# A vision tower with an expert LSTM: first masks spread by TensorE, routing tables turned inside the first eight steps, output bias as a 128-row product in every body

## What was changed

- The masks of steps 0 to 3 no longer come back from DRAM. As soon as the one-hot choices are there, TensorE turns the 16 columns of tile 0, ScalarE copies 64 of their positions as fp16, and 16 matmuls with a matrix that picks one row each (`pick`) spread them over 128 partitions of PSUM, from where `early_input` masks the input.
- Only the tables of the first 512 tokens are turned before the recurrence. Those of the other three windows are turned by TensorE in steps 2, 4 and 6 and copied by ScalarE in steps 2 to 7, and stored by DMA after that.
- The 12 and 12 matmuls on the hidden state of step 0, which is zero, are gone.
- The bias is no longer computed ahead and added. One matmul for each body, of 128 rows (16 of them filled, the rest zero), starts the accumulation of the output; it stands in the fourth step of the body (in the eighth step for the first).
- `weights_low`: five experts instead of three ahead of the copies of q and v in the last round, one ahead of the score sum, one ahead of each stream's head combination, and none after the routing (four before). `weights_high(6, 2)` stands after the first exps.
- Three memsets and the making of `pick` are on GpSimd.
- `EARLY` is 4, and `bo2` has 128 rows.

```diff
+        spare = mix[:, :, :].rearrange("p e n -> p (e n)")[0:16, sum(sizes.values()) + EXPERTS * GATES:].bitcast(F16)
+        pick = spare[:, 0:16 * P].rearrange("k (n m) -> k n m", n=16)
+        early = spare[:, 16 * P:16 * P + EARLY * PATCHES]
+        spread = quads[1][:, 2:4, :].rearrange("p j (n c) -> p (j n) c", c=EARLY * PATCHES)
...
+            sp.wait_ge(S["bias_cleared"], 1)
...
-            sp.dma_start(bo2[:, :], out_b).then_inc(S["w_out_in"], 16)
+            sp.dma_start(bo2[0:2 * EXPERTS, :], out_b).then_inc(S["w_out_in"], 16)
...
             store_routing(0)
-            store_routing(1)
-            sp.wait_ge(pair["scr_stored"][0], 32)
-            for half in range(2):
-                load_masks(half, half)
+            sp.wait_ge(pair["c_stored"][0], 16)
             for half in range(2):
                 load_weights(half, half)
-            store_routing(2)
-            store_routing(3)
-            for z in range(STREAMS):
-                sp.wait_ge(pair["scr_stored"][z], 32 * ROUNDS)
+            sp.wait_ge(pair["m_stored"][0], 16)
...
+            def turn_routing(n, bank):
+
+                for t in range(ROW_TILES):
+                    m = pe.transpose(tiles(1, bank)[t][0:4 * EXPERTS, :], ck[:, n * ROW_TILES + t, :], ident)
+                m.then_inc(pair["ck_tr"][n % STREAMS], 1)
+
+            warm_up(1, 0, 3)
+            pe.wait_ge(S["hot_ready"], 1)
+            pe.transpose(tiles(1, 0)[0][0:16, :], ck[:, 0, 16:32], ident).then_inc(S["hot_tr"], 1)
+            pe.wait_ge(S["pick_ready"], 1)
+            pe.wait_ge(S["early_ready"], 1)
+            for n in range(16):
+                m = pe.matmul(spread[:, n, :], pick[:, n, :], early, start=True, stop=True)
+            m.then_inc(S["spread_ready"], 1)
             pe.wait_ge(S["ck_ready"], 1)
-            for n in range(NSUPER):
-                z, bank = n % STREAMS, 2 + n // STREAMS
-                for t in range(ROW_TILES):
-                    m = pe.transpose(tiles(z, bank)[t][0:4 * EXPERTS, :], ck[:, n * ROW_TILES + t, :], ident)
-                m.then_inc(pair["ck_tr"][z], 1)
-
-            pe.wait_ge(S["ones_ready"], 4 + 1)
-            for n in range(NSUPER):
-                pe.wait_ge(pair["ckT_ready"][n % STREAMS], n // STREAMS + 1)
-                for t in range(ROW_TILES):
-                    at = (n * ROW_TILES + t) * P
-                    m = pe.matmul(bias_bank[n][:, t * P:(t + 1) * P], ckT[0:2 * EXPERTS, at:at + P], bo2[:, :],
-                                  start=True, stop=True)
-                m.then_inc(S["bias_psum"], 1)
+            turn_routing(0, 1)
...
+                if alone:
+                    m.then_inc(pair["gates_ready"][g], 1)
...
 
             pe.wait_ge(S["zeroed"], 1)
             for g in range(2):
                 pe.wait_ge(pair["mixed"][g], 1)
-            for z in range(STREAMS):
-                pe.wait_ge(pair["ckT_ready"][z], ROUNDS)
-            from_inputs(0, 0, 0)
-            from_inputs(1, 0, 0)
-            from_hidden(0, 0, 0)
+            from_inputs(0, 0, 0, alone=True)
+            from_inputs(1, 0, 0, alone=True)
+
+            def output_bias(t):
+
+                if t < 2:
+                    pe.wait_ge(pair["ckT_ready"][t], ROUNDS)
+                    pe.wait_ge(pair["maskT_ready"][t], ROUNDS)
+                else:
+                    pe.wait_ge(S["y_ready"], t - 1)
+                pe.matmul(y_bank[t % 2], ckT_all[:, t * P:(t + 1) * P], bo2[:, :], start=True, stop=False)
 
             def output(t, e):
...
-                if e == 0:
-                    if t < 2:
-                        pe.wait_ge(S["bias_added"], NSUPER)
-                    else:
-                        pe.wait_ge(S["y_ready"], t - 1)
...
-                              start=e == 0, stop=e == EXPERTS - 1)
+                              start=False, stop=e == EXPERTS - 1)
...
                 t, u, par, end = s // UNROLL, s % UNROLL, s % 2, s == IMAGES - 1
                 if not end:
                     from_inputs(0, s + 1, 1 - par, (0, 1))
-                from_hidden(1, s, par)
+                if s > 0:
+                    from_hidden(1, s, par)
                 if not end:
                     from_inputs(0, s + 1, 1 - par, (2,))
-                if s == 0:
-                    pe.wait_ge(S["bias_added"], 2)
                 turn(0, s)
+                if s in (2, 4, 6):
+                    if s == 6:
+                        pe.wait_ge(pair["ckT_ready"][1], 1)
+                        pe.wait_ge(pair["maskT_ready"][1], 1)
+                    turn_routing(s // 2, 2 + s // 2 % 2)
+                if s == UNROLL - 1:
+                    output_bias(0)
                 if t > 0:
                     output(t - 1, u)
+                    if u == 3:
+                        output_bias(t)
                 if not end:
                     from_inputs(1, s + 1, 1 - par)
                     from_hidden(0, s + 1, 1 - par, (0,))
+                if s == 0:
+                    pe.wait_ge(pair["maskT_ready"][0], 1)
                 turn(1, s)
...
-                    if w == 0 and not last:
-                        embedding(0, i + 1)
+                    if w == 0:
+                        if last:
+                            weights_high(6, 2)
+                        else:
...
+            act.wait_ge(S["hot_tr"], 1)
+            act.activation(early, quads[1][0:16, 0, 0:EARLY * PATCHES], ACT.Copy, scale=2.0).then_inc(S["early_ready"], 1)
+
+            def copy_weights(n, bank):
+                act.wait_ge(pair["ck_tr"][n % STREAMS], n // STREAMS + 1)
+                act.activation(ckT[:, n * SUPER:(n + 1) * SUPER], quads[1][0:32, bank, :], ACT.Copy
+                               ).then_inc(pair["ckT_ready"][n % STREAMS], 1)
+
+            def copy_masks(n, bank):
+                act.activation(maskT[0:32, n * SUPER:(n + 1) * SUPER], quads[1][0:32, bank, :], ACT.Copy, scale=2.0
+                               ).then_inc(pair["maskT_ready"][n % STREAMS], 1)
+
+            act.wait_ge(S["ckT_cleared"], 1)
+            copy_weights(0, 1)
...
+                if s == 0:
+                    copy_masks(0, 1)
...
+                if s in (2, 4, 6):
+                    copy_weights(s // 2, 2 + s // 2 % 2)
+                if s in (3, 5, 7):
+                    copy_masks(s // 2, 2 + s // 2 % 2)
...
-                    weights_low(0, 3)
+                    weights_low(0, 5)
...
+                if last:
+                    weights_low(5, 1)
...
-                    weights_low(3, 1)
+                    weights_low(6, 1)
                 for z in range(STREAMS):
                     heads, own = head_parts(z)
+                    if last and z == 1:
+                        weights_low(7, 1)
...
-            for n, (src, hot) in enumerate(((logits[:, :, :], FIRST), (lg[:, REST], SECOND))):
+            def choice(k, rows):
+                return ck[:, :, rows:rows + 16].rearrange("p t (e k) -> p t e k", k=2)[:, :, :, k]
+
+            for n, src in enumerate((logits[:, :, :], lg[:, REST])):
                 chain(dve.tensor_reduce(rt[:, n, :], src, AX_X, ALU.max))
                 chain(dve.tensor_tensor(lg[:, EQUAL], src, cols(n), ALU.is_equal))
                 chain(dve.tensor_tensor(lg[:, SCORE], lg[:, EQUAL], rank, ALU.mult))
                 chain(dve.tensor_reduce(rt[:, 2, :], lg[:, SCORE], AX_X, ALU.max))
-                chain(dve.tensor_tensor(lg[:, hot], lg[:, SCORE], cols(2), ALU.is_equal))
+                chain(dve.tensor_tensor(choice(n, 16), lg[:, SCORE], cols(2), ALU.is_equal))
                 if n == 0:
-                    chain(dve.scalar_tensor_tensor(out=lg[:, REST], in0=lg[:, FIRST], scalar=-BIG,
+                    chain(dve.scalar_tensor_tensor(out=lg[:, REST], in0=choice(0, 16), scalar=-BIG,
                                                    in1=logits[:, :, :], op0=ALU.mult, op1=ALU.add))
+            dve.sem_inc(S["hot_ready"])
             dve.tensor_tensor(rt[:, 6, :], rt[:, 1, :], rt[:, 0, :], ALU.subtract).then_inc(S["gap_ready"], 1)
-
-            def choice(k, rows):
-                return ck[:, :, rows:rows + 16].rearrange("p t (e k) -> p t e k", k=2)[:, :, :, k]
-
-            for k, hot in enumerate((FIRST, SECOND)):
-                chain(dve.tensor_copy(choice(k, 16), lg[:, hot]))
             dve.wait_ge(S["gexp_ready"], 1)
 
             chain(dve.tensor_scalar(rt[:, 3, :], rt[:, 7, :], 1.0, None, ALU.add))
             chain(dve.reciprocal(rt[:, 4, :], rt[:, 3, :]))
             chain(dve.tensor_tensor(rt[:, 5, :], rt[:, 7, :], rt[:, 4, :], ALU.mult))
-            for k, hot in enumerate((FIRST, SECOND)):
-                chain(dve.scalar_tensor_tensor(out=choice(k, 0), in0=lg[:, hot], scalar=0.5, in1=cols(4 + k),
+            for k in range(2):
+                chain(dve.scalar_tensor_tensor(out=choice(k, 0), in0=choice(k, 16), scalar=0.5, in1=cols(4 + k),
                                                op0=ALU.mult, op1=ALU.mult))
```

(113 more changed lines are left out.)

## The computation

```python
h = tok(x)                                    # [128 images, 16 tokens, 128]
h = h + attention(layernorm(h))
logits = layernorm(h) @ router_w + router_b   # the two best of 8 experts, rw = softmax of the two
expert_x = mask * flat_x                      # a token not routed to e is zero for e
# every expert, every choice k, scanned over the 128 images:
gates = xt @ Wi + h @ Wh + b
c = sigmoid(f) * c + sigmoid(i) * tanh(g)
h = sigmoid(o) * tanh(c)                      # init: h = c = 0
y_e = h @ Wo + bo
y = sum over k, e of mask * rw * y_e;  out = h_in + y
```

## The kernel as it stood

| | before |
|---|---|
| median of 3 runs | 661.87 us |
| the profiled execution's own time | 655.75 us |
| its span | 654.0 us |
| PE busy | 606.5 us, 93% |
| PEld busy (overlaps PE) | 277.9 us, 42% |
| DVE busy | 506.5 us, 77% |
| ACT busy | 298.7 us, 46% |
| POOL busy | 235.7 us, 36% |
| chain that ended last, by engine | PE 84%, DVE 8%, issue 3%, ACT 3%, DMA 2% |
| granted TensorE clock, 142 to 150 us / 150 to 155 us / 155 to 159 us / from 159 us on | 0.71 / 0.50 / 0.87 / 1.00 of full |

### One profiled run, no edit

How to read it: one execution, slowest core, us unless ns; L and a number is a source line. 1 busy time by engine, 2 the same in 40 slices (tenths; PEclk the granted TensorE clock), 3 DMA queues, 4 the chain that set the end, 5 groups by cost and what they waited for, 6 DMA issues and landing times.

```text
span 654.0 us, 20409 instructions
## 1 busy us (share of the span) xinstructions
PE 606.5 (93%) x8240; PEld 277.9 (42%) x8240; DVE 506.5 (77%) x1686; ACT 298.7 (46%) x862; POOL 235.7 (36%) x544
## 2 busy tenths in 40 slices
PE   6966973859999999999999999999999999999997
PEld 2433642544344444444444444444444444444443
DVE  0675879785888888888888888887888888888886
ACT  1322862432444445444544444444544454445443
POOL 1370000001444444444444444444444444444443
PEclk9977795767999999999999999999999999999999
DMA  8940000003111211211122211111112121111120
GB/s 297 382 176 2 2 1 2 3 5 64 51 51 58 61 56 55 51 55 50 55 53 63 63 54 54 51 54 50 54 55 66 55 59 50 55 51 54 51 64 19
DMA packets 34254, 41.67 MB, mean 64 GB/s; under 512 B 7256, under 2 KB 19816, under 8 KB 34160
## 3 DMA queue, kind: packets, MB, share of 16 engines
q1 hardware_dynamic: 34160, 40.37, 20.0%
HBM read 39.12 MB, written 1.25 MB: 62 GB/s over the span
## 4 chain that ended last, share of the span: by engine, by line
PE 84%; DVE 8%; issue 3%; ACT 3%; DMA 2%; SPq 0%; POOL 0%; DVEq 0%; POOLq 0%
PE quad L397 29%; PE quad L384 27%; PE quad L405 10%; PE quad L431 4%; PE quad L407 4%; PE quad L268 2%; PE quad L275 1%; DVE mix L649 1%; PE quad L341 1%; PE quad L334 1%; PE quad L310 1%; ACT w L488 1%; DVE bn L673 1%; DVE work L649 1%; DMA work<-in_patches_dram 1%
## 5 line engine op out<-in xcount | busy, mean ns | idle before, releaser
L947 POOL TENSOR_TENSOR hc<-work 128x128 f32<-128x128 f32 x256 | 124.6, 487 | 341.0 <-issue 194.3
L397 PE MATMUL quad<-w,h 128*32 128x512 f16 x3072 | 243.3, 384 | 0.7 <-DVE h L861 0.5
L384 PE MATMUL quad<-w,xm 128*32 128x512 f16 x3072 | 235.2, 383 | 0.6 <-DVE xm L871 0.6
L560 ACT ACTIVATE work<-quad 128x384 f32<-128x384 f32 (+1 forms) x512 | 182.0, 381 | 107.4 <-PE quad L397 107.4
L832 DVE SCALAR_TENSOR_TENSOR work<-work 128x256 f32<-128x256 f32 x256 | 117.7, 460 | 48.8 <-ACT work L560 48.7
L565 ACT ACTIVATE work<-quad 128x128 f32<-128x128 f32 x256 | 71.0, 277 | 154.3 <-PE quad L407 143.5
L397 PEld LDWEIGHTS quad<-w,h 128*32 128x32 f16 x3072 | 72.4, 94 | 133.9 <-DVE h L849 59.8
L861 DVE TENSOR_TENSOR h<-work,h 128x128 f16<-128x128 f32 x256 | 75.4, 295 | 28.5 <-DVE work L856 2.3
L953 POOL TENSOR_TENSOR mix<-hc 128x64 f32<-128x64 f32 x256 | 90.0, 352 | 20.1
L384 PEld LDWEIGHTS quad<-w,xm 128*32 128x32 f16 x3072 | 65.5, 96 | 61.4 <-DVE xm L871 29.7
L405 PE MATMUL quad<-cst,work 128*128 128x128 f32 x256 | 84.2, 329 | 0.3 <-ACT work L560 0.3
(11 more groups left out here) (139 smaller groups left out, 332.9 us busy)
## 6 DMA issues: line engine op xcount, KB each, us to landing
work<-scr_c SPq DMA_DIRECT2D x64, 256.0 KB, 3.2
work<-scr_m SPq DMA_DIRECT2D x64, 128.0 KB, 3.3
work<-in_patches_dram SPq DMA_DIRECT2D x4, 768.0 KB, 10.1
mix<-in_patches_dram SPq DMA_DIRECT2D x4, 768.0 KB, 11.2
w<-in_w_in_dram SPq DMA_DIRECT2D x1, 2048.0 KB, 13.3
mix<-in_w_in_dram SPq DMA_DIRECT2D x1, 2048.0 KB, 18.6
w<-in_w_hid_dram SPq DMA_DIRECT2D x1, 2048.0 KB, 19.3
out_dram<-h SPq DMA_DIRECT2D x16, 64.0 KB, 3.0
```

Source lines behind the costliest of these rows:

```text
L384: pe.matmul(gates(g, par)[32 * q:32 * q + 32], xm[:, par, part, 32 * e:32 * e + 32], w16[:, e, w, :], start=n == 0, stop=False)
L397: m = pe.matmul(gates(g, par)[32 * q:32 * q + 32], h16[:, 1 - par, part, 32 * e:32 * e + 32], w16[:, e, w, :], start=False, stop=n == 2)
L560: act.activation(gt[:, g, gates], gate_bank[g][par][:, gates], ACT.Tanh, scale=unscaled).then_inc(pair[ready][g], 1)
L947: pool.tensor_tensor(hc[:, cols], hs[:, par, cols], cst_s[:, half, in_half * SEQ + g * HALF:in_half * SEQ + (g + 1) * HALF], ALU.mult).the ...
```

## A guess before measuring

Bounds: VectorE's chain to 136 us, the masks' DMA, then TensorE balanced with the tanh and cell chain at 3.85 us a step. -6.5 - 2.0 + 1.7 + 2.1 + 0.7 + 3.2 = -0.8, about 661.1 us (656.8 to 664.8).

## Measured

Change in run time: -0.72%.

The changed kernel takes 656.88 us (median of 10 executions, 653.39 to 661.65) against 661.93 us for the kernel before (10, 661.17 to 665.23). The ratio is 0.9928, 95% interval 0.9901 to 0.9955: 0.7% faster, about 5 us.

The account below looks back on a forecast made before the run.

Parts of the forecast that it names:

- First input 6.5 us earlier: Ahead of the recurrence: masks skip DRAM, small turn, copy and 16 matmuls take about 3 us; first input near 143.2 us.
- Zero matmuls, 2 us: Step 0: dropping 24 matmuls on the zero state saves 2 us for both groups; twelve took 1.5 us at half clock.
- The feared way to slower: Start of the recurrence: clock rises no earlier, early steps stay longer at half clock, 6.5 us become about 3: 664.6 us.
- Low parts of the weights, +1.7 us: Attention's path: two more low parts ahead of the q copy, 2 x 1.23 us less VectorE's 0.74 us wait, add 1.7 us.
- Turns and copies of the tables in the first steps, +2.8 us together: Early recurrence: twelve turns in steps 2, 4 and 6 add 2.1 us; ScalarE's six table copies delaying tanh add 0.7 us.
- Bias product, +3.2 us: Recurrence loop: each bias product moves the next matmuls by 0.2 to 0.3 us; fifteen bodies add 3.2 us.
- the case that slack in the loop swallows the bias products and turns: Recurrence loop: the other way the forecast could miss, bias products and turns absorbed by slack, giving about 657 us.

## Afterwards

### Why the prediction was right in its direction and too high by 4 us

The forecast was 661.1 us, 0.8 us less than before, from six terms. The kernel came out at 656.9 us against 661.9, 5 us less, at the lower edge of the range of 656.8 to 664.8. The direction was right; the size of the gain was not.

The main cause of the gain is that the recurrence starts earlier, because the first masks no longer travel through DRAM, in a kernel where the bias products no longer stand ahead of the recurrence either. With the masks of the first four steps stored and loaded again, and all the rest of the change kept, the kernel took 662.33 us, a ratio of 1.0017 (0.9982 to 1.0052) to the kernel before: the whole 5 us is gone. In the traces the first gate matmul moved from 6.7 to 6.9 us after the logits to 12.4 us, and step 0, which then ran at half clock, from 2.2 to 4.1 us.

By the traces the masks alone would hardly have done it. In a second trace of the kernel before, of 660.85 us, the 32 bias matmul instructions ran at half clock, took 7.19 us and ended after the masks had arrived: the first gate matmul came 16.25 us after the logits. In the first trace they took 4.09 us and ended 0.6 us ahead of the first gate matmul. Between executions near the medians the first gate matmul came 9.3 to 9.6 us sooner (16.25 to 6.94 or 6.69). By the kernel with the masks through DRAM (12.43) the masks are 5.5 to 5.7 us of that, and the bias products and what else stood with them 3.8 us. This division compares traces; the bias products were not put back alone, so their share was not tested.

Point by point, the terms of the forecast and what they measured:

- **First input 6.5 us earlier.** That the masks' way through DRAM held up the start was right, the size not. The small turn, the copy and the spreading were put at about 3 us, for which no row was given; the masking began 2.3 to 2.6 us after the one-hot choices and the first gate matmul came 3.1 to 3.4 us after them. What was taken for "before" was one trace, in which the bias products took 4.09 us and were over in time; its execution, 655.75 us, was quicker than each of the ten timed ones. Measured from that trace the term is 6.9 us, from the second trace 9.3 to 9.6 us. The bias products as a second wait ahead of the recurrence had no term. This is the term that was most mis-sized.
- **Zero matmuls, 2 us.** Step 0 became shorter by 3.8 to 4.1 us. With the 24 matmuls put back it took 3.52 us instead of 2.22, so they are 1.3 us at full clock. The rest is the clock: without the three warming matmuls step 0 took 4.23 us, 2.0 us more, at a granted clock of 0.50 up to 155 us. So the 2 us are about right for half clock (4.23 against 6.06 to 6.32 us), and the missing part is the three warming matmuls, which stand in the diff and had no term. The feared way to slower, that the clock rises no earlier, did not come: it stood at full when the first gate matmul started.
- **Low parts of the weights, +1.7 us.** In an execution near the median they cost next to nothing there. From the first low part to the q copy VectorE took 4.41 us in the first trace of the kernel before and 5.97 us in the second, where it waited 2.30 us instead of 0.74; with two more low parts it took 5.98 to 6.08 us in the changed kernels. Against the first trace that is the 1.6 us that was forecast, against the second at most 0.1 us. With GpSimd's work moved away the whole attention stretch, 119.5 us, is within 0.3 us of the 119.2 us of the second trace.
- **Turns and copies of the tables in the first steps, +2.8 us together.** The first body of eight steps took 32.19 us instead of 30.67. Without any bias product it took 32.09, so at most 1.4 us are theirs, half of what was forecast. With the masks through DRAM it took 31.65 us, so some 0.5 us of the 1.4 may be the first mask copy and the early inputs. Why the turns cost less than forecast was not tested.
- **Bias product, +3.2 us.** Right. From the second body on the step with the bias product takes 4.06 us instead of 3.84 to 3.85, and without the products the recurrence was 3.34 us shorter.
- **Not in the forecast: GpSimd beside VectorE.** The new picking matrix is made by GpSimd just when VectorE normalizes the last input of the first round: four operations take 2.8 to 3.05 us instead of 1.11. With that work moved away the stretch from their start to the logits is 2.4 us shorter, the whole stretch to the logits 3.4 us, and the time was 653.17 us. The forecast gave the operations that were moved to GpSimd no cost.

The sum of the stretches in traces near the medians: +3.7 (attention, 119.20 to 122.89) - 9.6 (16.25 to 6.69) - 3.8 (6.06 to 2.22) + 4.1 (489.94 to 494.06) = -5.6 us, against -5.05 us by the medians. Two gains were forecast too small, the prelude by 3 us and step 0 by 1.8 us, and two costs too large, the low parts by about 1.6 us and the turns and copies by 1.4 us; the stall beside GpSimd, 2.4 us or more, was left out of the costs and hid part of that.

That 656.88 us falls just inside the range is luck. A time of about 657 us was also named, for the case that slack in the loop swallows the bias products and turns; the time came out there, but not for that reason, since the bias products cost their 3.3 us in full and the gain lay ahead of the loop.

The Trainium skill, page "SBUF — State Buffer", section "SBUF: two separate sides", says that VectorE and GpSimd share one pair of ports as an exclusive lock, held for a whole instruction, when VectorE's operation uses both of its ports. The measured 1.11 us against 2.8 to 3.05 us beside a CAST of 1.88 us agrees with that, but no trace shows which ports these operations use. What stays open is whether the memset of 0.65 us behind it adds anything by itself, since both were moved together.

### What to carry to other kernels

Before a stretch is priced from one trace, set the traced execution's own time beside the spread of the timed ones: here it lay 6 us under the median, and a piece of work that looked hidden (the bias products) was what set the start in an execution near the median. A small table on its way to all partitions need not pass through DRAM: 16 matmuls with a one-row picking matrix, 0.62 us in all, replaced a store and a load of 5 us, and three warming matmuls in the idle time ahead of a serial start were worth 1.7 to 2.0 us, more than removing 24 matmuls from it (1.3 us at full clock). An idle GpSimd is not free: look at which VectorE operations run beside what is given to it.

### What the runs showed of the hardware that was not expected

- The same 32 matmul instructions of 16 rows took 4.09 us in one execution of the kernel before and 7.19 us in another. In the second TensorE was busy for all of 148 to 160 us, and the granted clock stayed at 0.50 (1.2 of 2.4 GHz); it was 0.99 from 160 us on, after 5 us of the gate matmuls. In the first it was 0.92 while the bias products ran. The Trainium skill, "TensorE: Matmul & The Clock Gate", section "What's actually happening", says that the clock has two levels and follows how busy the engine has been; the rows show that a full busy time in the profile does not by itself mean the upper one.
- In the changed kernel's trace another group of four normalizing operations, at 25.78 us, took 5.29 us instead of 1.11, beside GpSimd's subtraction of the weights, which began at 25.80 us:

```profile
25.78 5.29 DVE L690 TENSOR_SCALAR mix<-mix,st 128x128 f32<-128x128 f32 x4
25.80 7.59 POOL L958 TENSOR_TENSOR w<-w,mix 128x512 f32<-128x512 f32 x5 [22.60 <-DMA mix<-in_w_in_dram]
```

  Each of the four took 1.35 to 1.45 us, about as long as the subtraction beside it (1.31 to 1.35 us). In the trace without the warming matmuls the group took 2.16 us, in the others, where GpSimd's first subtraction began 0.2 us before its end or later, 1.11 us. GpSimd is released there by the DMA of the weights and VectorE by the first patches, so which comes first differs by execution. It explains 4.2 us of the traced execution's 661.02 us; that it makes the scatter of the timed ones (653.39 to 661.65 us) is likely but was not shown.
